# Expert rows of a routed feed-forward layer: 23 blocks of 256 rows, against 16 blocks of 256 and 7 of 128

## The chip, the cores and the metric

The kernel runs on one core of one Trainium2 chip. The metric is the device time of one execution in microseconds (us). Of the kernel before, three executions were timed: 3653.21, 3654.36 and 3658.9 us, median 3654.36.

## What is computed

The input is 2 x 1024 tokens of 512 numbers, all in fp32. The reference normalises the tokens and adds two branches to the input: a sparse attention (16 heads, an indexer that keeps 128 keys for each query) and a mixture of experts. The change concerns the second one:

```
router_probs = softmax(x @ gate_w)                 # 2048 tokens, 8 experts
topk_w, topk_idx = top_k(router_probs, 2)          # each token goes to 2 experts
# rows sorted by expert: 4096 rows in 8 groups of unequal length
h   = silu(ragged_dot(rows, w1)) * ragged_dot(rows, w3)    # 512 -> 1792
out = ragged_dot(h, w2)                                    # 1792 -> 512
# back to the tokens' order, weighted by topk_w, the two added
```

## The kernel before, in words

Each fp32 operand of a product is split into a high and a low part of type fp32r (`_hi`, `_lo`), and each product is three matmuls (`three`, L439): high by high, high by low, low by high. They are the page's lines L441, L442 and L443. For each matmul there is a weight load of 128x128 (PEld in the trace).

Stages by the time of the trace: normalisation, projections and index scores of both batches (up to 814 us), the routing's end on VectorE (`route_end`, L943; up to 832 us), attention of both batches and their output projections (up to 2192 us), the expert stage (2206 to 3604 us), and gathering and mixing (to the end). Between stages all engines meet in a barrier (L434).

In the expert stage the 4096 routed rows lie in DRAM (`xs_d`), sorted by expert; each expert's part is filled up to a multiple of 256 (`BLK`, L34) with rows that nobody reads. How many blocks an expert needs is known only on the chip; 23 blocks (`NBLK`, L35) are enough for every routing, and all 23 are always worked through. `route_end` computes on the chip which expert owns which block (`owner`) and to which row each token goes (`slots`): a chain of small VectorE instructions in which each one waits for the one before (`link`, L900).

A block is 14 chunks (`KM`) of 128 of the expert's 1792 inner columns. For a chunk:

- SyncE (SP) loads a slice of the three weight matrices, 768 KB, into one of 7 buffers (`we`, L482), up to 7 chunks ahead.
- ScalarE (ACT) and VectorE (DVE) split the weights of the two first matrices (`wgu_hi` L850, `wgu_lo` L1017), ACT and GpSimd (POOL) that of the third (`wdn_hi` L860, `wdn_lo` L1506).
- TensorE (PE) multiplies (`up`, L1743): two matrices by four slices of 128 by three, 24 matmuls whose moving operand is the block's rows turned (`xeT`), 256 columns. Then `down_rows` (L1755): for each half of 128 rows three matmuls with a moving operand of 512 columns, 6 in all, added up over the 14 chunks in two PSUM banks. PE runs the `up` of the next chunk ahead of the `down_rows` of this one (`products`, L1765).
- Between the two ACT takes the silu (`sg` L842), DVE multiplies (`hf` L1308), and both split the result (`hT_hi` L844, `hT_lo` L1310).

Once in a block, behind chunk 8 (`NEXT_ROWS`), PE turns the rows of the next block with 8 transposes (`turn_rows`, L1735); ACT and DVE split them (`xeT_hi` L836, `xeT_lo` L1300). At a block's end ACT copies the sums out of PSUM (`ye`, L869) and sends them to DRAM (L871).

Each engine's program for the stage is a loop over blocks, with the 14 chunks written out in its body, and the last block behind it (`pe.Fori(0, NBLK - 1)`, L1777). Semaphore counts are worked out from the block's and the chunk's numbers.

Of the kernel before, what the change touches and what calls it, by code (L numbers as in the profile page):

```python
# [14 lines left out]
P = 128  # L15
# [19 lines left out]
NBLK = (2 * T - NE) // BLK + NE  # L35
ROWS = NBLK * BLK
# [55 lines left out]
def split_group(b, hp, u):  # L92

    each = PER_PAIR - NPE
    return b * PAIRS * each + NPR + hp * each + u * (NT0 + NPR + NT1)

# [12 lines left out]
def build(nc, io):  # L109
# [6 lines left out]
    with ctx:  # L116
# [46 lines left out]
        lim8 = place("lim8", [P, NE])  # L163
        iotab = place("iotab", [P, NBLK])
# [65 lines left out]
        r_cnt = place("r_cnt", [P, NE, NE])  # L230
        r_n = place("r_n", [P, 3, NE])
# [66 lines left out]
        xs_blk = xs_d.rearrange("(k a p) d -> k p a d", p=P, a=2)  # L298
        ys_blk = ys_d.rearrange("(k a p) d -> k p a d", p=P, a=2)
# [166 lines left out]
        def _(sp):  # L466
# [9 lines left out]
            def block_loads(k, expert, chunks, last):  # L476

                for m in chunks:
                    r = m % NWR
                    sp.wait_ge(wgulo_ok.sem, wgulo_ok.at(k * KM + m, NWR))  # L480
                    sp.wait_ge(wdnlo_ok.sem, wdnlo_ok.at(k * KM + m, NWR))
                    sp.dma_start(we[:, r, :], io["we"][expert * KM + m]).then_inc(we_in[r].sem, we_in[r].step)  # L482
                    if m == NWR and not last:
                        sp.wait_ge(xeT_full.sem, xeT_full.at(k * 2 + 1))
                        sp.dma_start(xe[:], xs_blk[k + 1]).then_inc(xe_in.sem, xe_in.step)
# [8 lines left out]
            for b in range(B):  # L494
# [28 lines left out]
            for b in range(B):  # L523
# [50 lines left out]
                if b == B - 1:  # L574

                    expert = sp.value_load(owner[0:1, 0:1], min_val=0, max_val=NE - 1)
                    sp.dma_start(xe[:], xs_blk[0]).then_inc(xe_in.sem, xe_in.step)
                    block_loads(0, expert, range(NWR), False)
# [4 lines left out]
            block_loads(0, expert, range(NWR, KM), False)  # L583
            with sp.Fori(1, NBLK - 1) as k:
                expert = sp.value_load(owner[0:1, bass.ds(k, 1)], min_val=0, max_val=NE - 1)
                block_loads(k, expert, range(KM), False)
            expert = sp.value_load(owner[0:1, NBLK - 1:NBLK], min_val=0, max_val=NE - 1)
            block_loads(NBLK - 1, expert, range(KM), True)
# [14 lines left out]
        def _(act):  # L603
# [229 lines left out]
            def rows_hi(k, halves=(0, 1)):  # L833
                for a in halves:
                    act.wait_ge(xeT_full.sem, xeT_full.at(k * 2 + a))
                    act.activation(xeT[0][:, parity(k), a * P:a * P + P],  # L836
                                               banks[:, a, :].rearrange("p (k t) -> p k t", k=KD), ACT.Copy).then_inc(xehi_ok.sem, xehi_ok.step)

            def inner(k, m):
                c, q = k * KM + m, m % 2  # L840
# [3 lines left out]
                act.activation(hT[0][:, q, :], hf[:, q, :], ACT.Copy).then_inc(hhi_ok.sem, hhi_ok.step)  # L844

            def up_hi(k, m):

                r = (m + 2) % NWR
                act.wait_ge(we_in[r].sem, we_in[r].at(k * (KM // NWR) + (m + 2) // NWR))
                act.activation(wgu[0][:, m % 2, :], we[:, r, 0:2 * D], ACT.Copy).then_inc(wguhi_ok.sem, wguhi_ok.step)  # L850

            def chunks(k, last):
                for m in range(KM):
                    c, q = k * KM + m, m % 2
                    if m:
                        inner(k, m)
                        up_hi(k, m)
# [3 lines left out]
                    if m in (NEXT_ROWS + 1, NEXT_ROWS + 2) and not last:  # L861
                        rows_hi(k + 1, (m - NEXT_ROWS - 1,))
                if not last:
                    inner(k + 1, 0)
                    up_hi(k + 1, 0)
# [3 lines left out]
                act.activation(ye[:], banks[:, 6:8, :], ACT.Copy).then_inc(ye_ok.sem, ye_ok.step)  # L869
                act.wait_ge(ye_ok.sem, ye_ok.at(k))  # L870
                act.dma_start(ys_blk[k], ye[:]).then_inc(ye_out.sem, ye_out.step)  # L871

            rows_hi(0)
            inner(0, 0)
            up_hi(0, 0)
            with act.Fori(0, NBLK - 1) as k:
                chunks(k, False)
            chunks(NBLK - 1, True)
# [11 lines left out]
        def _(dve):  # L890
# [52 lines left out]
            def route_end():  # L943
# [7 lines left out]
                link(dve.tensor_tensor(r_cnt[:], over(src[:, NTT - 1, :].unsqueeze(2), [P, NE, NE]), over(lim8[:].unsqueeze(1), [P, NE, NE]), ALU.is_gt))  # L951
                link(dve.tensor_reduce(r_n[:, 0, :], r_cnt[:], AX.X, ALU.add))
                link(dve.tensor_copy(r_n[:, 1, :], r_n[:, 0, :]))
                at, to, w = 1, 2, 1
                while w < NE:
                    link(dve.tensor_copy(r_n[:, to, 0:w], r_n[:, at, 0:w]))
                    link(dve.tensor_tensor(r_n[:, to, w:], r_n[:, at, w:], r_n[:, at, 0:NE - w], ALU.add))
                    at, to, w = to, at, 2 * w
                link(dve.tensor_tensor(r_ow[:], over(iotab[:].unsqueeze(2), [P, NBLK, NE]), over(r_n[:, at, :].unsqueeze(1), [P, NBLK, NE]), ALU.is_ge))
# [4 lines left out]
                link(dve.tensor_tensor(r_n[:, to, :], r_n[:, at, :], r_n[:, 0, :], ALU.subtract))  # L964
                link(dve.tensor_scalar(r_n[:, to, :], r_n[:, to, :], float(BLK), None, ALU.mult))
                link(dve.tensor_tensor(dst[:], r_rank[:], over(r_n[:, to, :].unsqueeze(1), full), ALU.add))
                link(dve.tensor_tensor(dst[:, 1:, :], dst[:, 1:, :], src[:, 0:NTT - 1, :], ALU.add))
                for k in range(2):
# [328 lines left out]
            def rows_lo(k, halves=(0, 1)):  # L1297
                for a in halves:
                    dve.wait_ge(xehi_ok.sem, xehi_ok.at(k * 2 + a))
                    dve.tensor_tensor(xeT[1][:, parity(k), a * P:a * P + P], banks[:, a, :].rearrange("p (k t) -> p k t", k=KD),  # L1300
                                                  plain(xeT[0][:, parity(k), a * P:a * P + P]), ALU.subtract).then_inc(xelo_ok.sem, xelo_ok.step)

            def chunks(k, last):
                for m in range(KM):
                    c, q = k * KM + m, m % 2
                    dve.wait_ge(silu_ok.sem, silu_ok.at(c))
                    dve.wait_ge(hlo_ok.sem, hlo_ok.at(c, 2))
                    dve.tensor_tensor(hf[:, q, :], banks[:, 2 + q, BLK:2 * BLK], sg[:, q, :], ALU.mult).then_inc(h_ok.sem, h_ok.step)  # L1308
                    dve.wait_ge(hhi_ok.sem, hhi_ok.at(c))
                    dve.tensor_tensor(hT[1][:, q, :], hf[:, q, :], plain(hT[0][:, q, :]), ALU.subtract).then_inc(hlo_ok.sem, hlo_ok.step)  # L1310
                    up_lo(c + 2, (m + 2) % NWR, q)
                    if m in (NEXT_ROWS + 1, NEXT_ROWS + 2) and not last:
                        rows_lo(k + 1, (m - NEXT_ROWS - 1,))

            rows_lo(0)
            with dve.Fori(0, NBLK - 1) as k:
                chunks(k, False)
            chunks(NBLK - 1, True)
# [15 lines left out]
        def _(pool):  # L1334
# [7 lines left out]
            pool.iota(lim8[:], [[BLK, NE]], base=0, channel_multiplier=0, allow_small_or_imprecise_dtypes=True)  # L1342
            pool.iota(iotab[:], [[1, NBLK]], base=0, channel_multiplier=0, allow_small_or_imprecise_dtypes=True).then_inc(rt_pool.sem, rt_pool.step)
# [175 lines left out]
        def _(pe):  # L1519
# [215 lines left out]
            def turn_rows(k):  # L1735
                pe.wait_ge(xe_in.sem, xe_in.at(k))
                for a in range(2):
                    pe.wait_ge(xelo_ok.sem, xelo_ok.at(k * 2 + a, 2))
# [4 lines left out]
            def up(k, m):  # L1743
# [3 lines left out]
                if m == 0:  # L1747
                    pe.wait_ge(xelo_ok.sem, xelo_ok.at(k * 2 + 1))
# [6 lines left out]
            def down_rows(k, m):  # L1755
                q = m % 2
                pe.wait_ge(hlo_ok.sem, hlo_ok.at(k * KM + m))
                pe.wait_ge(wdnlo_ok.sem, wdnlo_ok.at(k * KM + m))
                if m == 0:
                    pe.wait_ge(ye_ok.sem, ye_ok.at(k, 1))  # L1760
                for a in range(2):
# [3 lines left out]
            def products(k, last):  # L1765
# [83 lines left out]
```

## Time and profile before

| what | us |
|---|---|
| timed executions: lowest, median, highest | 3653.21, 3654.36, 3658.9 |
| profiled execution, span from its first to its last instruction | 3660.2 |
| PE busy / weight loads | 3219.4 / 2849.1 |
| DVE / ACT / POOL busy | 2305.4 / 1712.8 / 1439.2 |

The profiled execution is another one than the three timed ones; the page gives its span and nothing that lies around it. Its span is 5.8 us above the median of the three. Busy shares are means over very different stages, so the stage that is changed has to be read by itself, by the views with a window.

### The profile page before, as it was taken

The numbers are of one execution on the slowest core, as the hardware profiler recorded it, in microseconds if no ns is written. First come the engines' busy times: TensorE is split into PE (matmuls) and PEld (weight loads), VectorE is DVE, ScalarE is ACT, GpSimd is POOL, SyncE is SP. The second block draws the span as 40 slices with busy tenths as digits, with TensorE's granted clock in tenths as the row PEclk, the third lists the DMA queues.
The fourth block names the chain that finished last, engine by engine and source line by source line (L and its number), as shares of the span: only waits on it lengthen the run. The fifth ranks groups of instructions, "written<-read, shape, count | busy, mean of one in ns | idle before, by whom it ended". The sixth has DMA issues, their size and how long they took to land.

```text
span 3660.2 us, 61004 instructions
## 1 busy us (share of the span) xinstructions
PE 3219.4 (88%) x19240; PEld 2849.1 (78%) x19240; DVE 2305.4 (63%) x4120; ACT 1712.8 (47%) x3254; POOL 1439.2 (39%) x1130
## 2 busy tenths in 40 slices
PE   5687357658999998999999898999999999999993
PEld 5566245547888886788888778999999999999993
DVE  4799989997888885355655524455554545454544
ACT  3343223334555554255555524555555555555552
POOL 3453223433344443234333323444444444444445
PEclk9898668879999999999999999999999999999997
DMA  6200020021111114300000155555555565655556
GB/s 218 88 13 29 27 81 11 11 77 42 46 50 44 50 44 161 126 28 30 21 32 25 40 194 200 194 204 196 205 192 203 192 206 194 208 192 203 192 201 221
DMA packets 122082, 429.23 MB, mean 117 GB/s; under 512 B 13088, under 2 KB 20256, under 8 KB 119840
## 3 DMA queue, kind: packets, MB, share of 16 engines
q1 hardware_dynamic: 102000, 374.43, 29.8%
q0 software_dynamic: 6848, 29.36, 2.1%
q10 hardware_dynamic: 13168, 24.65, 1.8%
q8 instruction: 30, 0.49, 0.1%
q14 instruction: 36, 0.29, 0.0%
HBM read 353.95 MB, written 74.45 MB: 117 GB/s over the span
## 4 chain that ended last, share of the span: by engine, by line
PE 65%; DVE 18%; issue 10%; ACT 2%; DMA 2%; POOL 1%; DVEq 1%; SPq 0%; POOLq 0%; ACTq 0%
PE banks L441 21%; PE banks L442 20%; PE banks L443 20%; DVE acc L1127 6%; DVE m L988 2%; PE banks L1672 2%; DVE acc L996 1%; DVE PT_lo L1226 1%; DVE turned L1115 1%; DVE probs L1209 1%; DVE scaled L1113 1%; PE banks L1740 1%; DVE turned L1114 1%; POOL ow_lo L1490 1%; DMA g_b<-ys_d,slots 0%
## 5 line engine op out<-in xcount | busy, mean ns | idle before, releaser
L1506 POOL TENSOR_TENSOR wdn_lo<-we,wdn_hi 128x512 fp32r<-128x512 f32 x322 | 571.8, 1776 | 837.4 <-ACT wdn_hi L860 837.4
L441 PE MATMUL banks<-xeT_hi,wgu_hi 128*128 (+1 forms) x2576 | 730.0, 283 | 1.5 <-DVE xeT_lo L1300 1.5
L443 PE MATMUL banks<-xeT_hi,wgu_lo 128*128 (+1 forms) x2576 | 729.6, 283 | 0.0
L442 PE MATMUL banks<-xeT_lo,wgu_hi 128*128 (+1 forms) x2576 | 729.5, 283 | 0.0
L1444 POOL TENSOR_SCALAR probs<-probs,rinv 128x128 f32<-128x128 f32 (+6 forms) x224 | 349.7, 1568 | 686.9 <-DVE rinv L1215 686.9
L1017 DVE TENSOR_TENSOR wgu_lo<-we,wgu_hi 128x1024 fp32r<-128x1024 f32 x324 | 397.1, 1226 | 175.8 <-ACT wgu_hi L850 167.8
L441 PEld LDWEIGHTS banks<-xeT_hi,wgu_hi 128*128 128x128 f32 x2576 | 494.0, 192 | 14.9 <-issue 1.9
L442 PEld LDWEIGHTS banks<-xeT_lo,wgu_hi 128*128 128x128 f32 x2576 | 494.0, 192 | 11.6
L443 PEld LDWEIGHTS banks<-xeT_hi,wgu_lo 128*128 128x128 f32 x2576 | 493.9, 192 | 0.0
L1308 DVE TENSOR_TENSOR hf<-banks,sg 128x256 f32<-128x256 f32 x322 | 136.8, 425 | 373.6 <-ACT sg L842 373.6
L850 ACT ACTIVATE wgu_hi<-we 128x1024 fp32r<-128x1024 f32 x322 | 335.5, 1042 | 0.0
L842 ACT ACTIVATE sg<-banks 128x256 f32<-128x256 f32 x322 | 123.3, 383 | 442.0 <-PE banks L443 441.8
L1127 DVE SCALAR_TENSOR_TENSOR acc<-relu,iw,acc 128x256 f32<-128x256 f32 (+6 forms) x224 | 299.1, 1390 | 10.7 <-ACT relu L699 8.8
L1209 DVE CUSTOM_DVE_ANT_0 probs<-banks,acc 128x128 f32<-128x128 f32 (+7 forms) x256 | 192.1, 750 | 175.9 <-PE banks L443 175.3
L768 ACT ACTIVATE PT_hi<-banks 128x512 fp32r<-128x512 f32 (+3 forms) x384 | 187.7, 489 | 206.1 <-PE banks L1672 205.3
L441 PE MATMUL banks<-wdn_hi,hT_hi 128*128 128x512 f32 x644 | 254.8, 396 | 0.5 <-DVE hT_lo L1310 0.5
L442 PE MATMUL banks<-wdn_lo,hT_hi 128*128 128x512 f32 x644 | 254.5, 395 | 0.0
L441 PE MATMUL banks<-ikT_hi,iqT_hi 128*128 128x512 f32 (+3 forms) x352 | 139.1, 395 | 128.6 <-ACT relu L699 127.3
L443 PE MATMUL banks<-wdn_hi,hT_lo 128*128 128x512 f32 x644 | 250.6, 389 | 0.0
L1226 DVE TENSOR_TENSOR PT_lo<-banks,PT_hi 128x512 fp32r<-128x512 f32 (+3 forms) x384 | 208.1, 550 | 67.2 <-ACT PT_hi L768 66.3
L1310 DVE TENSOR_TENSOR hT_lo<-hf,hT_hi 128x256 fp32r<-128x256 f32 x322 | 137.5, 427 | 155.8 <-ACT hT_hi L844 155.8
L726 ACT ACTIVATE probs<-probs,nmax 128x128 f32<-128x128 f32 (+7 forms) x256 | 198.1, 774 | 66.3 <-DVE nmax L1209 66.2
(250 smaller groups left out, 7868.8 us busy)
## 6 DMA issues: line engine op xcount, KB each, us to landing
we<-in_we SPq DMA_DIRECT2D x324, 768.0 KB, 4.2
oT_d<-oT SPq DMA_DIRECT2D x64, 256.0 KB, 2.1
oT_raw<-oT_d SPq DMA_DIRECT2D x32, 512.0 KB, 3.5
xs_d<-zero SPq DMA_DIRECT2D x23, 512.0 KB, 5.4
xe<-xs_d SPq DMA_DIRECT2D x23, 512.0 KB, 5.6
ys_d<-ye ACTq DMA_DIRECT2D x23, 512.0 KB, 4.7
wh_raw<-in_wh SPq DMA_DIRECT2D x32, 320.0 KB, 2.9
ow_raw<-in_ow SPq DMA_DIRECT2D x32, 256.0 KB, 3.6
```

Of the source, the lines that this page charges most:

```text
L441: pe.matmul(out, left[0], right[0], start=start, stop=False, skip_group_check=True)
L442: pe.matmul(out, left[0], right[1], start=False, stop=False, skip_group_check=True)
L443: return pe.matmul(out, left[1], right[0], start=False, stop=stop, skip_group_check=True)
L726: act.activation(a, a, ACT.Exp, bias=nmax[:, i:i + 1], scale=-1.0, accum_out=row_sum[:, i:i + 1]).then_inc(exps.sem, exps.step)
L768: act.activation(PT[0][:, jj % 3, lo:512], banks[:, shared_bank(u, o), lo:512], ACT.Copy).then_inc(sh_hi.sem, sh_hi.step)
L850: act.activation(wgu[0][:, m % 2, :], we[:, r, 0:2 * D], ACT.Copy).then_inc(wguhi_ok.sem, wguhi_ok.step)
L1017: dve.tensor_tensor(wgu[1][:, q, :], we[:, r, 0:2 * D], plain(wgu[0][:, q, :]), ALU.subtract).then_inc(wgulo_ok.sem, wgulo_ok.step)
L1127: dve.scalar_tensor_tensor(a, relu[:, r, 0:EXT[i]], iw[:, i, bass.ds(h, 1)], a, ALU.mult, ALU.add).then_inc(acc_ok.sem, acc_ok.step)
L1209: dve.tensor_tensor_reduce(probs[:, OFF[i]:OFF[i + 1]], scores_psum(i % 2, EXT[i]), acc[:, OFF[i]:OFF[i + 1]], -SCALE, 3.0e38, ALU.add, AL ...
L1226: dve.tensor_tensor(PT[1][:, jj % 3, lo:512], banks[:, shared_bank(u, o), lo:512], plain(PT[0][:, jj % 3, lo:512]), ALU.subtract).then_inc ...
L1444: pool.tensor_scalar(a, a, rinv[:, i:i + 1], None, ALU.mult).then_inc(p_norm.sem, p_norm.step)
L1506: pool.tensor_tensor(wdn[1][:, 1 - q, :], we[:, (m + 1) % NWR, 2 * D:], plain(wdn[0][:, 1 - q, :]), ALU.subtract).then_inc(wdnlo_ok.sem, w ...
```

## The change

The unit of an expert's part becomes 128 rows. At most 39 units are needed (`UNITS`), in 16 blocks of two units and 7 blocks of one: again 23 blocks. An expert's units are taken from the pairs first, and what is left over, from the single ones; which unit lies where is worked out in `route_end`. The order of the blocks is fixed: seven groups of pair, pair, single, then two pairs. In a single block the `up` matmuls have 128 columns in place of 256, `down_rows` has 3 matmuls in place of 6, there are 4 transposes in place of 8, and the ACT and DVE instructions on the rows have half the columns. Weights are loaded and split in all 23 blocks as before. The loops of PE, ACT, DVE and SP now go over groups, with three blocks written out in the body, and have 7 passes; POOL's still goes over blocks. The core of the diff:

```diff
-NBLK = (2 * T - NE) // BLK + NE
-ROWS = NBLK * BLK
+UNITS = (2 * T - NE) // P + NE
+NPAIR = T // P
+NSINGLE = UNITS - 2 * NPAIR
+NBLK = NPAIR + NSINGLE
+ROWS = UNITS * P
+UNITS_MAX = T // P
...
+GROUP = (2, 2, 1)
+GROUP_TILES = sum(GROUP)
+GROUPS = NSINGLE
+TAIL = NPAIR - 2 * NSINGLE
+def block_number(it, j):
+    return it * len(GROUP) + j
+def following(it, j):
+    return (it, j + 1) if j + 1 < len(GROUP) else (it + 1, 0)
...
-            def block_loads(k, expert, chunks, last):
+            def block_rows(it, j):
+                if GROUP[j] == 2:
+                    sp.dma_start(xe[:], xs_pair[it * 2 + j]).then_inc(xe_in.sem, xe_in.step)
+                else:
+                    sp.dma_start(xe[:, 0, :], xs_one[it]).then_inc(xe_in.sem, xe_in.step)
...
-                    with sp.Fori(0, NBLK) as k:
-                        sp.dma_start(xs_blk[k], zero[:]).then_inc(zero_out.sem, zero_out.step)
+                    with sp.Fori(0, NPAIR) as k:
+                        sp.dma_start(xs_pair[k], zero[:]).then_inc(zero_out.sem, zero_out.step)
+                    with sp.Fori(0, NSINGLE) as k:
+                        sp.dma_start(xs_one[k], zero[:, 0, :]).then_inc(zero_out.sem, zero_out.step)
...
-                act.activation(sg[:, q, :], banks[:, 2 + q, 0:BLK], ACT.Silu).then_inc(silu_ok.sem, silu_ok.step)
+                act.activation(sg[:, q, 0:n], banks[:, 2 + q, 0:n], ACT.Silu).then_inc(silu_ok.sem, silu_ok.step)
...
-            with act.Fori(0, NBLK - 1) as k:
-                chunks(k, False)
-            chunks(NBLK - 1, True)
+            with act.Fori(0, GROUPS) as it:
+                for j in range(len(GROUP)):
+                    chunks(it, j, False)
+            for j in range(TAIL):
+                chunks(GROUPS, j, j == TAIL - 1)
...
+                link(dve.tensor_tensor(r_x[:], r_n[:, at], r_n[:, 0], ALU.subtract))
+                link(dve.tensor_scalar(r_x[:, 0, :], r_x[:, 0, :], float(NPAIR), None, ALU.min))
...
+                link(dve.tensor_tensor(r_ge[:], dst[:], over(r_lim[:].unsqueeze(1), full), ALU.is_ge))
+                link(dve.tensor_tensor(r_ge[:], r_ge[:], over(r_far[:].unsqueeze(1), full), ALU.mult))
+                link(dve.tensor_tensor(dst[:], dst[:], r_ge[:], ALU.add))
...
-                        last = three(pe, banks[:, 2 + q, w * BLK:w * BLK + BLK], cut(wgu, slice(None), q, slice(w * D + c * P, w * D + c * P + P)),
-                                     cut(xeT, slice(None), at(half + c)), c == 0, c == KD - 1)
+                        last = three(pe, banks[:, 2 + q, w * BLK:w * BLK + n], cut(wgu, slice(None), q, slice(w * D + c * P, w * D + c * P + P)),
+                                     cut(xeT, slice(None), at(half + c), slice(0, n)), c == 0, c == KD - 1)
...
-                for a in range(2):
+                for a in range(GROUP[j]):
                     last = three(pe, banks[:, 6 + a, :], cut(hT, slice(None), q, slice(a * P, a * P + P)), cut(wdn, slice(None), q), m == 0, m == KM - 1)
...
-            with pe.Fori(0, NBLK - 1) as k:
-                products(k, False)
-            products(NBLK - 1, True)
+            with pe.Fori(0, GROUPS) as it:
+                for j in range(len(GROUP)):
+                    products(it, j, False)
+            for j in range(TAIL):
+                products(GROUPS, j, j == TAIL - 1)
```

PE, at the end of the loop's body before: the last chunk's `down_rows` of a block, the branch back, and the `up` that follows (`hT` are the rows between the two layers, `wdn` the third matrix; a row's last figure is the moving operand's shape).

```order
L443 MATMUL banks<-xeT_hi,wgu_lo 128x256
L441 MATMUL banks<-wdn_hi,hT_hi 128x512 [waits wdnlo_ok,hlo_ok]
L442 MATMUL banks<-wdn_lo,hT_hi 128x512
L443 MATMUL banks<-wdn_hi,hT_lo 128x512
L441 MATMUL banks<-wdn_hi,hT_hi 128x512
L442 MATMUL banks<-wdn_lo,hT_hi 128x512
L443 MATMUL banks<-wdn_hi,hT_lo 128x512
L1777 REGISTER_ALU
L1777 COMPARE_AND_BRANCH
```

PE now, inside a single block, from one chunk to the next:

```order
L475 MATMUL banks<-xeT_hi,wgu_lo 128x128
L473 MATMUL banks<-wdn_hi,hT_hi 128x512 [waits wdnlo_ok,hlo_ok]
L474 MATMUL banks<-wdn_lo,hT_hi 128x512
L475 MATMUL banks<-wdn_hi,hT_lo 128x512
L1829 REGISTER_ALU
L473 MATMUL banks<-xeT_hi,wgu_hi 128x128 [waits h_ok,wgulo_ok]
```

Six `down_rows` matmuls of 512 columns became three, and the `up` matmuls have 128 columns; their number, 24, and the semaphores waited for are the same. Between PE's loop entry and the branch back there were 467 rows in such a listing (weight loads not counted), and there are 1328 now; on ACT 90 and 259, on DVE 66 and 194, on SP 50 and 146.

DVE in `route_end` now, the piece in which `slots` are worked out (`r_b` holds each token's place within its expert, `r_lim`, `r_far` and `r_x` the offsets of the expert's pairs and singles):

```order
L1039 TENSOR_SCALAR r_x<-r_x 128x8
L1041 COPY r_b<-r_rank 128x128
L1042 TENSOR_TENSOR r_b<-r_b,r_a 128x120
L1043 TENSOR_TENSOR r_ge<-r_b,r_lim 128x128
L1044 TENSOR_TENSOR r_ge<-r_ge,r_far 128x128
L1045 TENSOR_TENSOR r_b<-r_b,r_ge 128x128
L1046 TENSOR_TENSOR r_b<-r_b,r_x 128x128
L1048 TENSOR_TENSOR r_mk<-r_oh,r_b 128x128
```

Where two instructions of 128 columns stood (L966 and L967 of before) six stand now. From the count of blocks (L951 of before) to `slots` the chain had 22 instructions and has 39.

## Rows read from the trace of the kernel before

**Rows 1.** Busy time by engine in one stretch: PE, PEld, DVE, ACT, POOL; clock, DMA share, GB/s.
```profile
2310.00:2371.00 61.00, 61.00 (x435) 57.34 (x434) 30.70 (x45) 34.16 (x61) 24.83 (x14) 1.00 0.59 200
```

**Rows 2.** The chain that ended last, expert stage: start, us, what (two blocks' transposes).
```profile
2373.97 0.87 PE banks L1740 x8
2434.49 0.87 PE banks L1740 x8
```

**Rows 3.** Timeline of PE, end of an `up` and start of a `down_rows`: start, us, engine, line.
```profile
2372.30 0.28 PE L443 MATMUL banks<-xeT_hi,wgu_lo 128*128 x1
2372.42 0.40 PE L441 MATMUL banks<-wdn_hi,hT_hi 128*128 128x512 f32 x1
2372.65 0.40 PE L442 MATMUL banks<-wdn_lo,hT_hi 128*128 128x512 f32 x1
```

**Rows 4.** Timeline of PE, attention stage: matmuls of 128 columns, first, second, twelfth.
```profile
1956.21 0.23 PE L441 MATMUL banks<-wh_hi,ckvT_hi 128*128 128x128 f32 x1
1956.27 0.27 PE L442 MATMUL banks<-wh_lo,ckvT_hi 128*128 128x128 f32 x1
...
1957.38 0.28 PE L443 MATMUL banks<-wh_hi,ckvT_lo 128*128 128x128 f32 x1
```

**Rows 5.** Timeline of one chunk in the expert stage, PE, ACT, DVE.
```profile
2601.72 0.40 PE L441 MATMUL banks<-wdn_hi,hT_hi 128*128 128x512 f32 x1
2601.92 0.38 ACT L842 ACTIVATE sg<-banks 128x256 f32<-128x256 f32 x1 [1.50 <-PE banks L443]
...
2604.07 0.62 ACT L860 ACTIVATE wdn_hi<-we 128x512 fp32r<-128x512 f32 x1
2604.19 1.22 DVE L1017 TENSOR_TENSOR wgu_lo<-we,wgu_hi 128x1024 fp32r<-128x1024 f32 x1 [0.52 <-ACT wgu_hi L850]
...
2605.98 0.40 PE L441 MATMUL banks<-wdn_hi,hT_hi 128*128 128x512 f32 x1
```

**Rows 6.** Groups by shape, ACT, 2290 to 3560 us: count, busy us, mean ns, idle before.
```profile
L850 ACT ACTIVATE wgu_hi<-we 128x1024 fp32r<-128x1024 f32 x294 | 306.3, 1042 | 0.0
...
L836 ACT ACTIVATE xeT_hi<-banks 128x512 f32 x42 | 24.3, 578 | 0.0
```

**Rows 7.** Busy time by engine, stretch with the highest DMA rate, columns as in rows 1.
```profile
50.00:60.00 10.00, 5.29 (x30) 4.80 (x29) 4.02 (x16) 4.71 (x20) 8.26 (x30) 0.83 1.04 386
```

**Rows 8.** Timeline of the routing's end: DVE's chain and PE behind the barrier.
```profile
826.83 0.23 DVE L951 TENSOR_TENSOR r_cnt<-r_a,lim 128x64 f32<-128x64 f32 x1
...
830.12 0.17 DVE L965 TENSOR_SCALAR r_n<-r_n 128x8 f32<-128x8 f32 x1
830.33 0.29 DVE L966 TENSOR_TENSOR r_b<-r_rank,r_n 128x128 f32<-128x128 f32 x1
830.65 0.28 DVE L967 TENSOR_TENSOR r_b<-r_b,r_a 128x120 f32<-128x120 f32 x1
...
832.26 0.18 DVE L971 CAST slots<-r_sl 128x32 int32<-128x32 f32 x1
...
832.56 0.80 PE L441 MATMUL banks<-ckvT_hi,wh_hi 128*128 128x512 f32 x1 [18.97 <-DVEq L436]
```

**Rows 9.** DMA, 2215 to 2280 us: instruction queue q8: packets, MB, share of 16 engines.
```profile
q8 instruction: 4, 0.07, 0.4%
```

**Rows 10.** DMA issues of the page: count, KB each, us to landing.
```profile
we<-in_we SPq DMA_DIRECT2D x324, 768.0 KB, 4.2
ident<-in_ident SPq DMA_DIRECT2D x1, 64.0 KB, 1.8
```

**Rows 11.** Busy time by engine, stretch of attention, columns as in rows 1.
```profile
1708.00:1712.00 4.00, 4.00 (x38) 4.00 (x37) 1.75 (x5) 2.16 (x5) 0.00 (x0) 1.00 0.00 0
```

**Rows 12.** Busy time in a stretch, columns as in rows 1 (expert stage's start).
```profile
2210.00:2212.00 2.00, 2.00 (x9) 2.00 (x10) 0.00 (x0) 0.38 (x1) 0.00 (x0) 0.50 0.78 271
```

**Rows 13.** Timeline of PE in the stretch of rows 12, matmuls of 256 columns.
```profile
2210.52 0.41 PE L443 MATMUL banks<-xeT_hi,wgu_lo 128*128 128x256 f32 x1
2210.73 0.41 PE L441 MATMUL banks<-xeT_hi,wgu_hi 128*128 128x256 f32 x1
```

More of the change, by code:

```diff
@@ L162, in build @@
         iota8 = place("iota8", [P, NE])
[L163 to L164 removed]
+        limits = place("limits", [P, UNITS_MAX])
+        iotab = place("iotab", [P, NPAIR])
         BATCH = cursor[0]
@@ L574, in _ @@
                 if b == B - 1:
-                    expert = sp.value_load(owner[0:1, 0:1], min_val=0, max_val=NE - 1)
-                    sp.dma_start(xe[:], xs_blk[0]).then_inc(xe_in.sem, xe_in.step)
-                    block_loads(0, expert, range(NWR), False)
+                    expert = block_owner(0, 0)
+                    block_rows(0, 0)
+                    block_loads(0, 0, expert, range(NWR), False)
                 if b < B - 1:
@@ L581, in _ @@
                 barrier(sp, 5 + 2 * b)
[L583 to L588, printed above, removed]
+            block_loads(0, 0, expert, range(NWR, KM), False)
+            for j in range(1, len(GROUP)):
+                block_loads(0, j, block_owner(0, j), range(KM), False)
+            with sp.Fori(1, GROUPS) as it:
+                for j in range(len(GROUP)):
+                    block_loads(it, j, block_owner(it, j), range(KM), False)
+            for j in range(TAIL):
+                block_loads(GROUPS, j, block_owner(GROUPS, j), range(KM), j == TAIL - 1)
             for m in range(2):
@@ L960, in route_end @@
+                link(dve.scalar_tensor_tensor(r_x[:, 1, :], r_x[:, 0, :], -2.0, r_x[:, 1, :], ALU.mult, ALU.add))
+                for lo, n, ends in ((0, NPAIR, 0), (NPAIR, NSINGLE, 1)):
+                    link(dve.tensor_tensor(r_ow[:, lo:lo + n], over(iotab[:, 0:n].unsqueeze(2), [P, n, NE]),
+                                           over(r_end[:, ends, :].unsqueeze(1), [P, n, NE]), ALU.is_ge))
                 link(dve.tensor_reduce(r_of[:], r_ow[:], AX.X, ALU.add))
@@ L1294, in _, with tile_lo @@
                 barrier(dve, 5 + 2 * b)
[L1297 to L1303, printed above, removed]
+            def tile_lo(it, j, a):
+                half = parity(block_number(it, j))
+                dve.wait_ge(xehi_ok.sem, xehi_ok.at(first_tile(it, j) + a))
+                dve.tensor_tensor(xeT[1][:, half, a * P:a * P + P], banks[:, a, :].rearrange("p (k t) -> p k t", k=KD),
+                                              plain(xeT[0][:, half, a * P:a * P + P]), ALU.subtract).then_inc(xelo_ok.sem, xelo_ok.step)
@@ L1309, in chunks @@
                     dve.wait_ge(hhi_ok.sem, hhi_ok.at(c))
[L1310 removed]
+                    dve.tensor_tensor(hT[1][:, q, 0:n], hf[:, q, 0:n], plain(hT[0][:, q, 0:n]), ALU.subtract).then_inc(hlo_ok.sem, hlo_ok.step)
                     up_lo(c + 2, (m + 2) % NWR, q)
[L1312 to L1313 removed]
@@ L1315, in _ @@
[L1315 to L1318, printed above, removed]
+                    if not last and 0 < m - NEXT_ROWS <= GROUP[after[1]]:
+                        tile_lo(*after, m - NEXT_ROWS - 1)
+            for a in range(GROUP[0]):
+                tile_lo(0, 0, a)
+            with dve.Fori(0, GROUPS) as it:
+                for j in range(len(GROUP)):
+                    chunks(it, j, False)
+            for j in range(TAIL):
+                chunks(GROUPS, j, j == TAIL - 1)
@@ L1753, in up, with down_rows @@
                 last.then_inc(gu_full.sem, gu_full.step)
[L1755 to L1758, printed above, removed]
+            def down_rows(it, j, m):
+                c, q = block_number(it, j) * KM + m, m % 2
+                pe.wait_ge(hlo_ok.sem, hlo_ok.at(c))
+                pe.wait_ge(wdnlo_ok.sem, wdnlo_ok.at(c))
                 if m == 0:
-                    pe.wait_ge(ye_ok.sem, ye_ok.at(k, 1))
-                for a in range(2):
+                    pe.wait_ge(ye_ok.sem, ye_ok.at(block_number(it, j), 1))
+                for a in range(GROUP[j]):
@@ L1780, in _ @@
+            for j in range(TAIL):
+                products(GROUPS, j, j == TAIL - 1)
             barrier(pe, 8)
```

151 lines of the change are left out of this document (93 added, 58 removed).

## The prediction

> **What bounds the kernel now.** The change touches two places, the expert stage and the routing's end, so I read the views of these stretches and not the page's shares. First the busy time by engine in a stretch of the expert stage [rows 1]: PE is busy 61.00 of 61.00 us at a granted clock of 1.00, which is 2.4 GHz; ACT, the next, 34.16. The reader is to see that only PE is full and that the DMA share is 0.59 at 200 GB/s. Then the chain that ended last [rows 2]: it runs through PE's matmuls alone there, and the transposes return every 2434.49 - 2373.97 = 60.52 us, in 23 blocks. One group of 8 transposes takes 0.87 us [rows 2]. A chunk is the time from one `down_rows` to the next, 2605.98 - 2601.72 = 4.26 us [rows 5]; 14 chunks and the transposes make 60.5, which is the block. So in this stage a microsecond less of PE's issue is a microsecond less of the kernel, until another engine's chain gets longer than PE's chunk.
>
> What counts on PE is the spacing of starts, since recorded durations overlap. A matmul of 256 columns follows the one before after 2372.42 - 2372.30 = 0.12 us, one of 512 after 2372.65 - 2372.42 = 0.23 [rows 3]. With 0.232 for the latter, 6 of them take 1.39 us, and the 24 `up` matmuls the remaining 4.26 - 1.39 = 2.87, 0.1196 each.
>
> **The change, part by part.**
>
> *`up` with 128 columns.* The expert stage has no fp32r matmul of 128 columns; the nearest rows are the value projections of attention, three matmuls per product with a weight load for each, as here. From the second to the twelfth there are ten spacings in 1957.38 - 1956.27 = 1.11 us: 0.111 each, at a full clock. The first to the second is 0.06 [rows 4]: behind wider matmuls one narrow matmul finds its weights loaded already. So 24 take 23 x 0.111 + 0.06 = 2.61 us, against 2.87: 0.26 saved. Half the columns save a tenth of the time. Bounds: 0.12, the spacing of 256 columns, if nothing is saved, and 0.87 / 8 = 0.109, the transposes' [rows 2]. I take 0.111, the row that has the same operands' types and the same weight loads.
>
> By the Trainium skill, in "TensorE: Matmul & The Clock Gate", section "Back-to-back issue gap", a sustained stream of weight load and matmul at 128 columns runs at about 81 ns each; an estimate by that is 24 x 0.081 = 1.94 us for an `up`, and with it the sum would come out at about 3500 us. The trace differs with its 111 ns, and the measurement decides.
>
> *`down_rows` with 3 in place of 6.* 3 x 0.232 = 0.70 us saved per chunk [rows 3].
>
> Per chunk 0.26 + 0.70 = 0.96 us are saved, and 3.30 remain. There are 7 x 14 = 98 such chunks: **94.1 us**.
>
> *Transposes.* Seven blocks have 4 in place of 8: 28 x 0.109 = **3.1 us** [rows 2].
>
> *Does PE stay the bound?* Weights are loaded and split for 23 blocks as before, now in 3.30 us per chunk where the block is single. In rows 5 a chunk's chain on ACT goes from `sg` at 2601.92 to the end of `wdn_hi` at 2604.07 + 0.62 = 2604.69: 2.77 us, before any of it gets shorter. From 1042 ns at 1024 columns [rows 6] and 0.62 us at 512 [rows 5], 128 columns less are 0.10 us less; `sg`, `hf` and `hT_hi` have them, so about 2.45. With one `xeT_hi` of 0.58 [rows 6], which two chunks of the fourteen carry, it is 3.0. DVE ends `wgu_lo` for the chunk after next at 2604.19 + 1.22 = 2605.41 [rows 5], 3.5 us after `sg`, so 3.7 after the end of the `up` (`sg` starts 0.2 behind it). PE wants it after a `down_rows`, an `up` and a `down_rows`: 0.70 + 2.61 + 0.70 = 4.01. It fits unshortened, with 0.3 to spare, and with 0.6 if the row instructions get shorter. I cost all of this at nothing; the cover is this 0.3 to 0.6, and where it is gone PE waits for `wgu_lo`, a few tenths in a chunk.
>
> The loads need 768 KB in 3.30 us, 238 GB/s where they had 200 [rows 1]; another stretch has 386 [rows 7]. SP runs up to 7 chunks ahead, some 23 us, and a load lands after 4.2 [rows 10]: nothing. The zero fill of `xs_d` is 7 x 256 KB shorter, 1.8 MB of the stretch with 386 GB/s [rows 7], at most 4.8 us; PE works on projections beside it there, and goes on behind it, so nothing. `ye` is shorter 7 times and POOL's table longer, both beside PE: nothing.
>
> *Routing.* `route_end` lies on the path: PE waits 18.97 us at the barrier behind it [rows 8]. From the count of blocks to `slots` the 22 instructions take from 826.83 to 832.26 + 0.18, 5.6 us. There are 39 now. A step of 8 columns follows the one before after 830.33 - 830.12 = 0.21 us, one of 128 after 0.32 [rows 8]. Of the 17 added, 11 are of 8 columns (2.3 us), four work on all tokens (1.3 us, the copy among them), a second reduction and a second comparison add 0.5, less what the first comparison loses: **+4.0 us**, all of it in the open, because the whole chain is serial and the barrier is behind it.
>
> *Longer loop bodies.* PE's body grows from 467 to 1328 rows, and the branch back is taken 6 times. In the old loop the branch costs nothing: the block of 60.52 us is fully explained by matmuls. Queue q8 brought 4 packets of some 16 KB while PE went through its first block [rows 9], and after 2280 us the DMA view has none for twenty blocks: the body of one block is kept and not fetched again. By the rows' ratio three blocks are 1328 / 467 x 4 = 11 packets, and whether so many are kept, no row shows. If not, the branch back waits for a fetch. Its price lies between 0 and what a transfer takes in this stage, 4.2 us; 64 KB alone land after 1.8 [rows 10]. I take 1.0 for each: the nearer row, less what PE has still queued when its sequencer reaches the branch. **+6 us**, bounds 0 and 6 x 4.2 = 25. ACT's, DVE's and SP's bodies grow too, to 259, 194 and 146 rows; attention's loop has 196 on DVE without a gap, and I put ACT's into the same bounds.
>
> The rule that speaks against the change is in the Trainium skill, "Runtime: NRT & Kernel Launch", section "Instruction fetch mechanics": PE holds 128 KiB of instructions in blocks of 16 KiB, and a taken branch to what is not held waits for a DMA. An estimate by it is that 11 blocks are not held, so all 6 branches wait.
>
> *Sum.* -94.1 - 3.1 + 4.0 + 6 = -87 us. Against the profiled execution's 3660.2 us that is 3573; against the median of the timed runs, 3654.4, which lies 5.8 below the profiled one, **3567 us**.
>
> **The rivals.**
>
> *The branch back waits in full.* Each of the six costs 4.2 us in place of 1.0: 3567 + 19 = 3586. For it speaks the body's size, against it that PE's queue covers part and that a 64 KB load takes 1.8. It decides if a gap of over 2 us stands before the `up` that follows a single block.
>
> *Narrow matmuls cost what wide ones do.* If the spacing stays at 0.12, 0.26 x 98 = 25 us go: 3592. Against it speak rows 4, for it that 128 and 256 columns are already so near.
>
> *The time follows the columns.* From 0.232 at 512 and 0.12 at 256 a line leads to 0.064 at 128, and the 0.06 in rows 4 has such a value once. Then `up` takes 1.5 us and PE's chunk 2.2, less than ACT's chain of 2.45, which would set the chunk: (4.26 - 2.45) x 98 = 177 us, 3654 - 177 - 3 + 10 = 3484. Against it stand the ten spacings of 0.111.
>
> *Slower: PE's clock falls in the single blocks.* At the stage's start, when PE had been idle at the barrier, the granted clock is 0.50, 1.2 GHz [rows 12], and 256 columns take 2210.73 - 2210.52 = 0.21 us [rows 13], 1.75 times as long. If all of a single block ran so, a chunk would take 3.30 x 1.75 = 5.8 us, 1.5 more than now: 98 x 1.5 = 147 us lost, 3654 + 147 + 10 - 3 = 3808. It decides if the clock is at the lower level for more than 0.96 / (5.8 - 3.3) = 0.4 of the single blocks. Against it: in attention a stretch with 38 matmuls in 4.00 us, 0.105 us each, so mostly narrow ones, is at 1.00 [rows 11], and PE has no gap in the single blocks in which it would idle.
>
> *It doesn't do what it says.* The numbers of blocks and matmuls are fixed in the program, whatever the routing on the chip gives, so this is nearly excluded; it would leave 3654 to 3658.
>
> **How the numbers follow.** Forecast 0.75, the branch in full 0.12, no gain from narrow matmuls 0.06, time by columns 0.02, clock 0.03, no effect 0.02. The forecast's own range goes from no cost at the branch and a spacing of 0.109 (3567 - 6 - 5 = 3556) to a branch of 2 us (3573). With the second case, up to 3587, 0.85 or so lie inside, so the range is **3556 to 3588**. About 0.2%, 7 us, is what a measurement of this kernel can tell from no change. Faster by more than that: 0.95; within it 0.02; slower 0.03.
>
> **What would show it.** In the changed profile's chain the transposes should come 60.5 us apart behind pairs and about 47 behind a single block, with 0.111 between matmuls of 128 columns and PE idle for nothing else. DVE's chain from the count to `slots` should take 9.6 us. Queue q8 should show packets in each pass if the body isn't kept. I am wrong if PE waits for `wgu_lo` or `hT_lo` in each chunk of a single block, if the clock there is below 1.00, or if the gap at the branch is above 2 us.

## The result and the profile after

The changed kernel takes 3601.07 us (median of 4 runs, 3600.27 to 3603.94), the kernel before 3656.63 on the same chip (3653.21 to 3659.57): a ratio of 0.9845, 95% interval 0.9831 to 0.9859. That is 55.6 us less, where 87 were forecast, and the time lies above the range, by 13 us. The profiled execution took 3600.53 us, its span is 3598.7.

Three of the four terms can be read off. The routing's chain on DVE, start, us and what, first and last row:

```profile
823.09 0.29 DVE L1009 TENSOR_TENSOR r_cnt<-r_a,limits 128x128 f32<-128x128 f32 x1
...
832.62 0.18 DVE L1050 CAST slots<-r_sl 128x32 int32<-128x32 f32 x1
```

From 823.09 to 832.62 + 0.18 it takes 9.7 us where it took 5.6 [rows 8]: +4.1, the forecast's +4.0.

The timeline of PE over one chunk of a single block (the trace gives no shape for the `up` matmuls inside the loop, narrow or wide; the ones here are of 128 columns):

```profile
2371.61 0.44 PE L473 MATMUL banks<-wdn_hi,hT_hi 128*128 128x512 f32 x1
2371.89 0.40 PE L474 MATMUL banks<-wdn_lo,hT_hi 128*128 128x512 f32 x1
2372.12 0.40 PE L475 MATMUL banks<-wdn_hi,hT_lo 128*128 128x512 f32 x1
2372.36 0.22 PE L473 MATMUL banks<-xeT_hi,wgu_hi 128*128 x1
2372.41 0.28 PE L474 MATMUL banks<-xeT_lo,wgu_hi 128*128 x1
2372.53 0.28 PE L475 MATMUL banks<-xeT_hi,wgu_lo 128*128 x1
...
2374.87 0.28 PE L475 MATMUL banks<-xeT_hi,wgu_lo 128*128 x1
2374.99 0.44 PE L473 MATMUL banks<-wdn_hi,hT_hi 128*128 128x512 f32 x1
```

The chunk takes 2374.99 - 2371.61 = 3.38 us, against 4.26 in a pair [rows 5]. The narrow matmuls have their 0.111, and the second follows the first after 0.05, near the 0.06 of [rows 4]. But the first wide matmul behind them is followed after 2371.89 - 2371.61 = 0.28 in place of 0.23 [rows 3]: what is saved at one edge is given back at the other. Forecast was 3.30, so 0.08 x 98 = 7.8 us of the gain are missing.

The larger part is at the branch back, at which PE goes from a single block to the pair of the next group. The timeline of PE there, first of six (in brackets the idle time and the releaser that the trace infers):

```profile
2382.45 0.39 PE L475 MATMUL banks<-wdn_hi,hT_lo 128*128 128x512 f32 x1
2386.57 0.38 PE L473 MATMUL banks<-xeT_hi,wgu_hi 128*128 x1 [3.74 <-DVE wgu_lo L1096]
```

PE is idle for 3.74 us; the other five gaps are 3.14, 3.71, 2.86, 3.67 and 2.94. The waits of 2290 to 3500 us (who waits, for whom, us in total, times, longest) have them twice, for the matmuls and for the weight loads:

```profile
PE banks L473 <- DVE wgu_lo L1096: 20.1, 6, 3.7
PEld banks L473 <- issue: 22.6, 6, 4.2
```

The two rows name different causes. DVE's `wgu_lo` that the first one means ran from 2384.53 to 2385.76 and is for the chunk after; the one that this `up` needs had ended at 2381.72. "issue" says that the engine waited for nothing that the profile shows.

Behind the gap the clock is at its lower level. Busy time in three stretches, columns as in rows 1:

```profile
2370.00:2382.00 12.00, 12.00 (x98) 11.59 (x98) 7.20 (x11) 7.49 (x15) 6.38 (x4) 1.00 0.67 224
2387.60:2390.90 3.30, 3.30 (x18) 3.30 (x17) 0.00 (x0) 0.00 (x0) 0.35 (x1) 0.50 0.92 285
2908.00:2915.00 7.00, 7.00 (x53) 6.75 (x54) 2.08 (x3) 2.90 (x5) 2.36 (x2) 1.00 0.78 266
```

In the single block the granted clock is 1.00; after five of the six gaps it is 0.50 (1.2 GHz) for a while, after the one at 2905 (2.86 us) it stays at 1.00. The last chunk of a group with its branch takes 9.06, 8.17, 8.89, 6.69, 8.92 and 8.27 us. The seventh group ends without a branch, since what follows is written out: 3.57. The sum of the six differences from 3.57, with 0.43 us that two following chunks lose, is 29.0 us, where 6 were forecast. 29.0 - 6 + 7.8 = 31 is the miss.

The queue that brings PE's instructions, on the page (packets, MB, share):

```profile
q8 instruction: 112, 1.84, 0.2%
```

The page of before has 30. That this queue is PE's shows below, where it is the one that grows when PE's program alone is lengthened. The DMA view of 2290 to 3480 us:

```profile
q8 instruction: 81, 1.33, 0.4%
```

These are 81 packets of 16 KB where before had none: the body of three blocks is fetched anew in each pass.

### The profile page after: what moved, and what is told of

Same layout as the page of the kernel before. It is cut to its first block, busy times and chain, and to the rows that moved or that the text cites. A ratio compares the mean times of both kernels' runs of the same rounds, so it can differ in the third digit from the quotient of the medians.

```text
span 3598.7 us, 59921 instructions
## 1 busy us (share of the span) xinstructions
PE 3130.1 (87%) x18918; PEld 2770.7 (77%) x18918; DVE 2279.1 (63%) x4130; ACT 1686.1 (47%) x3247; POOL 1436.5 (40%) x1130
## 4 chain that ended last, share of the span: by engine, by line
PE 64%; DVE 18%; issue 11%; ACT 2%; DMA 2%; POOL 2%; DVEq 1%; SPq 0%; POOLq 0%; ACTq 0%
PE banks L473 21%; PE banks L474 20%; PE banks L475 20%; DVE acc L1206 6%; DVE m L1067 2%; PE banks L1755 2%; DVE acc L1075 1%; DVE PT_lo L1305 1%; DVE turned L1194 1%; DVE probs L1288 1%; DVE scaled L1192 1%; POOL ow_lo L1573 1%; DVE turned L1193 1%; PE banks L1823 1%; POOL g_a L1597 0%
## 5 line engine op out<-in xcount | busy, mean ns | idle before, releaser
L473 PE MATMUL banks<-xeT_hi,wgu_hi 128*128 (+1 forms) x2576 | 723.2, 281 | 21.6 <-DVE wgu_lo L1096 20.1
L1388 DVE TENSOR_TENSOR hf<-banks,sg 128x256 f32<-128x256 f32 (+1 forms) x322 | 123.9, 385 | 340.2 <-ACT sg L890 340.2
L890 ACT ACTIVATE sg<-banks 128x256 f32<-128x256 f32 (+1 forms) x322 | 113.1, 351 | 424.0 <-PE banks L475 423.9
L473 PE MATMUL banks<-wdn_hi,hT_hi 128*128 128x512 f32 x546 | 221.5, 406 | 0.5 <-DVE hT_lo L1390 0.5
L1390 DVE TENSOR_TENSOR hT_lo<-hf,hT_hi 128x256 fp32r<-128x256 f32 (+1 forms) x322 | 126.2, 392 | 145.3 <-ACT hT_hi L892 145.3
L474 PE MATMUL banks<-wdn_lo,hT_hi 128*128 128x512 f32 x546 | 216.1, 396 | 0.0
L475 PE MATMUL banks<-wdn_hi,hT_lo 128*128 128x512 f32 x546 | 213.4, 391 | 0.0
```

The source lines that it names most:

```text
L473: pe.matmul(out, left[0], right[0], start=start, stop=False, skip_group_check=True)
L474: pe.matmul(out, left[0], right[1], start=False, stop=False, skip_group_check=True)
L475: return pe.matmul(out, left[1], right[0], start=False, stop=stop, skip_group_check=True)
```

## The experiments

PE's body of one block is 57 KB by the size of the built programs, so two blocks are 114; that of the changed kernel is about 165. Each kernel was timed against the kernel before on its own chip.

**Without the branch.** On PE alone:

```diff
-            with pe.Fori(0, GROUPS) as it:
+            for it in range(GROUPS):
                 for j in range(len(GROUP)):
                     products(it, j, False)
```

> The changed kernel with PE's part of the expert stage written out in full: no loop and no branch on PE there, the same matmuls in the same order; ACT, DVE, POOL and SP keep their loops. Theory A (PE's sequencer waits for its own instructions at the branch back, and the clock falls after the gap): the six passages from a single block to a pair cost some 29 us now; without a branch each goes as the seventh, 3.6 us for the last chunk of the group, PE has no gap of about 3 us before the up of the pair, and the time is 3601 - 29 = 3572 us (3568 to 3578). Queue q8 then brings each block's instructions once, some 4 packets per block, hidden. Rival B (PE waits there for DVE's wgu_lo, or ACT is late behind ye, as the trace's releaser says): the gaps stay, 3601 us within 4. Rival C (the long bodies of ACT, DVE or SP wait for instructions): the gaps stay as in B.

Measured: 3573.68 us (before 3658.11), ratio 0.9768, interval 0.9752 to 0.9785. At the place of the first gap (columns as in rows 1):

```profile
2377.00:2388.00 11.00, 11.00 (x84) 10.47 (x84) 5.65 (x9) 6.52 (x14) 4.87 (x3) 1.00 0.75 247
```

No gap of PE is left between the first chunk and the tail, the clock stays at 1.00, and each group's last chunk takes 3.57 us. Queue q8 has 71 packets between 2290 and 3480 us, all hidden: here fetching in sequence costs nothing, fetching behind a branch does. The bodies of ACT, DVE and SP are as long as in the changed kernel and cost nothing. Theory A holds; B and C fall.

**Two loops.** `block_number` becomes `it + j * NPAIR`, `GROUP = (2, 1)`, and on ACT, DVE and PE (SP likewise):

```diff
-            with pe.Fori(0, GROUPS) as it:
-                for j in range(len(GROUP)):
-                    products(it, j, False)
-            for j in range(TAIL):
-                products(GROUPS, j, j == TAIL - 1)
+            for j, n in ((0, NPAIR), (1, NSINGLE)):
+                with pe.Fori(0, n - 1) as it:
+                    products(it, j, False)
+                products(n - 1, j, j == 1)
```

> The changed kernel with two loops in place of one: first 16 pairs, then 7 single blocks, each loop's body one block on every engine, the last of each written out behind it. The matmuls are the same in number and size. Theory A: PE's bodies are some 57 and 50 KB, as the one of the kernel before that was kept, so no branch waits: 3601 - 29 = 3572 us (3568 to 3578), single blocks' chunks still 3.38 us. Rival B (the passage from a single block to a pair costs, whatever the branch): there is no such passage left, so also about 3572. Rival D (a branch behind a single block costs because narrow matmuls leave PE's queue less to cover it with): six branches behind single blocks remain, each some 3 to 5 us, so about 3600.

Measured: 3570.07 us, ratio 0.9757, interval 0.9740 to 0.9773: faster than both kernels. DMA view of 2290 to 3480 us:

```profile
q8 instruction: 7, 0.11, 0.0%
```

Six come at 3137 to 3220 us, where the code goes on from one loop to the other, and one at 3476, behind the second; the loops bring none. No wait of PE is left, a chunk of a single block takes 3.38. D falls: branches behind single blocks cost nothing where the body is kept.

**Long bodies without narrow blocks.** The kernel before, on PE alone (for three; for two likewise):

```diff
-            with pe.Fori(0, NBLK - 1) as k:
-                products(k, False)
+            with pe.Fori(0, (NBLK - 1) // 3) as it:
+                for j in range(3):
+                    products(it * 3 + j, False)
+            for k in range((NBLK - 1) // 3 * 3, NBLK - 1):
+                products(k, False)
```

> The kernel before (23 blocks of 256 rows, no narrow matmuls, old routing), PE's loop body alone lengthened to three blocks: 7 passes, 6 branches taken, two blocks written out behind. PE's body is then about 171 KB, as long as the changed kernel's. Theory A: 6 branches at 3.1 to 5.5 us, +29 us on 3656.6, so 3686 (3675 to 3692), gaps of about 3 us on PE at each third block's end and more packets on queue q8. Rivals B, C and D: no single block, no long body elsewhere, so 3656.6 within 4.

> The kernel before, PE's loop body of two blocks: 11 passes, 10 branches taken, about 114 KB of PE instructions, some 7 to 8 packets. Theory A with a store that keeps about 8 packets: no gap, 3656.6 within 4, no packets on q8 after the second pass. Theory A with a smaller store: 10 branches at some 4.9 us, +49, 3705. Rivals B, C and D: 3656.6 within 4.

Measured: 3668.75 us with three (ratio 1.0028, interval 1.0017 to 1.0039), 3670.07 with two (1.0029, 1.0017 to 1.0040). The waits of both, 2290 to 3500 us:

```profile
PE banks L441 <- issue: 8.7, 6, 1.9
```

```profile
PE banks L441 <- issue: 10.4, 10, 1.3
```

Both numbers expected were wrong. A long body does cost something in the kernel before (B to D expected nothing), and two blocks are already too long to be kept, by the DMA view of 2290 to 3480 us of the body of two:

```profile
q8 instruction: 88, 1.44, 0.5%
```

But a branch costs 1.2 us with two blocks and 1.8 with three, not 4.9, and the clock stays at 1.00. Something made the same fetch dearer in the changed kernel.

It shows in the order of transfers. First the changed kernel. SP's issue of a weight load in the timeline:

```profile
2379.72 0.33 SPq L527 DMA_DIRECT2D we<-in_we  x1
```

The DMA view of 2380.6 to 2383.6 us (busy tenths in 40 slices; q1 brings SP's loads, and 0.79 MB is this one):

```profile
DMA  0997990052099775899599599799945606301520
...
q1 hardware_dynamic: 141, 0.79, 74.1%
```

The DMA view of 2383.6 to 2383.8 us:

```profile
q8 instruction: 1, 0.02, 30.0%
```

The load goes out 3.12 us before PE runs dry (its last matmul ends) at 2382.84, its burst lasts until 2383.5, and only then, at 2383.7, the instruction packet starts. In all six passages the load is issued at -3.12 us, counted from the moment at which PE runs dry, its last packet starts at +0.58 to +0.67, and the instruction packet starts near that end, at +0.04 to +0.96: three times behind it, three times up to 0.6 us ahead of it. PE goes on 2.75 to 2.91 us behind the instruction packet. Now the body of two: SP's issue and PE's gap in the timeline:

```profile
2329.73 0.33 SPq L482 DMA_DIRECT2D we<-in_we  x1
...
2334.33 0.39 PE L443 MATMUL banks<-wdn_hi,hT_lo 128*128 128x512 f32 x1
2335.53 0.38 PE L441 MATMUL banks<-xeT_hi,wgu_hi 128*128 128x256 f32 x1 [0.80 <-issue]
```

Here the load goes out 4.99 us before PE runs dry at 2334.72, and the packet starts 1.8 us before that (the DMA view of 2332.8 to 2333.0 has it). PE goes on 2.6 us behind it. So from the packet on the fetch takes about the same, 2.6 to 2.9 us; what differs may be whether a weight load stands in front. By the Trainium skill, "DMA: Bandwidth & Descriptors", section "Queues, rings and completion order", each DMA engine takes its rings in turn but drains a whole packet of many descriptors before it changes over. An instruction packet that starts near the burst's end agrees with that, but the trace does not say on which DMA engine a packet ran. The next four kernels test whether the load is the cause.

**The load held back.** In the changed kernel, on SP:

```diff
+                    hold = m == NWR - 1 and j == 0 and not (isinstance(it, int) and it == 0)
+                    if hold:
+                        behind = in_register(sp, gu_full.at(c - m + 1))
...
+                    if hold:
+                        sp.wait_ge(gu_full.sem, behind)
                     sp.dma_start(we[:, r, :], io["we"][expert * KM + m]).then_inc(we_in[r].sem, we_in[r].step)
```

> The changed kernel, all loops as they are, with one wait more on SP: in the first block of a group (but the very first) the load of the seventh chunk's weights goes out only when PE has finished the second up of that block, that is behind PE's branch back. In the changed kernel this load is issued 3.12 us before PE runs dry, in all six passages, and the q8 packet that PE waits for starts only where its burst ends, 0.04 to 0.96 us after PE ran dry; PE starts again 2.75 to 2.91 us behind that packet. Theory A2 (the fetch of the branch's target queues behind the weight load): with the burst out of the way the packet goes out some 2.5 us earlier, the gap falls from 2.9 to 3.7 us to under 1 us, the clock stays at 1.00, and the time is 3573 to 3580 us. Theory A1 (the fetch alone costs that much, and the load only happens to be there): the gaps stay, 3601 within 4. Theory B (PE waits for DVE's wgu_lo there): the gaps stay, or grow with the later load, 3601 or more.

Measured: 3583.44 us (before 3658.13), ratio 0.9792, interval 0.9776 to 0.9809: one wait more makes the changed kernel 17.6 us faster by the medians, and 19 by the two ratios (0.9845 and 0.9792), each to the kernel before measured beside it. The packet now starts 1.3 to 1.6 us before PE runs dry; the gap at the first branch is

```profile
2385.69 0.39 PE L475 MATMUL banks<-wdn_hi,hT_lo 128*128 128x512 f32 x1
2387.50 0.38 PE L473 MATMUL banks<-xeT_hi,wgu_hi 128*128 x1 [1.43 <-issue]
```

and the DMA view of 2384.6 to 2385.0 us has its packet:

```profile
q8 instruction: 1, 0.02, 15.0%
```

The six gaps are 1.16 to 1.60 us, the clock stays at 1.00, and the last chunks take 4.99 to 5.43 us: 1.65 each above 3.57, 9.9 in all. Of the 29.0 us this is the fetch itself; the other 19.1 came from the load in front, by longer gaps (20.1 - 8.4 = 11.7) and by what PE loses behind them, put down to the clock (7.4). A2 holds in its mechanism; its sizes were missed, with gaps above the 1 us it expected and a time 3 us above its 3573 to 3580. With the load in no one's way the trace also names no engine for five of the six gaps; for one it still names a DVE instruction.

> The kernel before with PE's body of two blocks (3670 us, ten gaps of 0.8 to 1.3 us), with the same wait on SP in every block but the first: the load of the seventh chunk's weights goes out behind PE's second up of the block. There the load is issued 4.99 us before PE runs dry and its burst ends with the q8 packet, 1.3 to 1.8 us before PE runs dry. Theory A2: without the burst ahead the packet goes out earlier and PE's queue covers the fetch in full: no gap, 3658 us within 4. Theory A1: ten gaps as before, 3670.

The same wait in the kernel with a body of two: 3668.66 us, ratio 1.0033 (1.0022 to 1.0045), ten gaps of 0.76 to 1.14, packets at -1.65 to -1.94. A2's number was wrong: the packet had hardly been held up there to begin with (on the mean -1.64 without the wait and -1.83 with it), and PE has 1.3 to 1.9 us of work left when the packet starts, which does not cover the fetch.

> The kernel before with PE's body of two blocks, the same load made later by less: in every block but the first it waits for ACT's wdn_hi for the block's first chunk, which ends 2.8 us before PE runs dry, so that its burst stands where it stood in the changed kernel, or a little later. Theory A2: the q8 packet starts about 0.9 to 1.3 us after PE ran dry, ten gaps of 3.7 to 4.2 us with the clock at 0.50 for a while behind each, some 4.5 us more per branch than now: 3670 + 45 = 3715 (3700 to 3725), of which the gaps are about 29 us and the clock the rest. Theory A1: 3670 within 4.

Here the condition was `wdnhi_ok.at(k * KM)`. Measured: 3670.26 us, ratio 1.0035 (1.0023 to 1.0046), gaps of 0.80 to 1.17. It missed its aim, the 3715 us that A2 expected: the load went out at -2.62 us and its burst began at -1.7, in nine of ten passages just behind the packet at about -1.85. So a load that comes behind the packet does not delay it. Hence a fourth, in which the burst stands in front:

```diff
+                    hold = m == NWR - 1 and not (isinstance(k, int) and k == 0)
+                    if hold:
+                        behind = in_register(sp, wguhi_ok.at(k * KM + 1))
...
+                    if hold:
+                        sp.wait_ge(wguhi_ok.sem, behind)
```

> The kernel before with PE's body of two blocks (3670 us), the load of the seventh chunk's weights held until ACT's wgu_hi for the block's second chunk, which ends 3.4 us before PE runs dry. In the run with the shorter hold the burst began 1.7 us before PE ran dry, just behind the q8 packet at -1.85, and so could not be in its way. Now the load should be issued some 3.1 us before PE runs dry, as in the changed kernel, and its burst should stand from -2.2 to +0.8 across the moment at which the fetch is asked for. Theory A2 (the fetch queues behind a weight load that is under way): the q8 packets move from -1.8 to between 0 and +1, the ten gaps grow from 1.0 to 2.8 to 3.8 us, and the clock falls behind some of them: 3670 + 10 x (2.3 + 0 to 1.8) = 3693 to 3711. Theory A1 (narrow blocks, not the load, made the gaps long): gaps of 1.0 us, 3670 within 4.

Measured: 3693.63 us (before 3657.15), ratio 1.0096, interval 1.0079 to 1.0112. SP's issue and PE's first gap in the timeline:

```profile
2330.35 0.33 SPq L487 DMA_DIRECT2D we<-in_we  x1
...
2333.10 0.39 PE L443 MATMUL banks<-wdn_hi,hT_lo 128*128 128x512 f32 x1
2336.41 0.38 PE L441 MATMUL banks<-xeT_hi,wgu_hi 128*128 128x256 f32 x1 [2.92 <-DVE wgu_lo L1022]
```

The packet, in the DMA view of 2333.7 to 2333.9 us:

```profile
q8 instruction: 1, 0.02, 30.0%
```

The waits, 2290 to 3500 us:

```profile
PE banks L441 <- DVE wgu_lo L1022: 26.1, 10, 3.0
```

The load goes out 3.14 us before PE runs dry at 2333.49, the packets start at -0.30 to +0.34, where they started at -1.83 to -1.27. One load per block, moved by 1.85 us by one wait more, makes ten gaps of 2.30 to 2.95 us out of ten of about 1.0, in a kernel without a narrow matmul. The clock falls to 0.50 behind five of them. And the trace again blames DVE's `wgu_lo`, which here, too, only happened to end within the gap. A2 holds: the time is at the lower end of its range, packets and gaps came somewhat earlier and shorter than it expected, and A1's 3670 is excluded.

**How long a body is kept.** The kernel before, body of one block, with `up` in 10 of 14 chunks issued in halves of 128 columns; this changes the sums of `up`, and only instructions and transfers are read from it.

> The kernel before, PE's body still one block, but in 10 of its 14 chunks each matmul of up is issued as two of 128 columns, 240 matmuls more: PE's body grows from some 57 to some 88 KB, which lies between the body that was kept (57) and the one that was fetched anew in each pass (114). Only the packets of queue q8 and the gaps count here; the time grows by the narrow matmuls, 23 x 10 x about 2.5 us, to some 4230 us. If 88 KB are kept: no q8 packets between the second pass and the last block, no gap at the branch. If not: some 6 packets in each pass and a gap of 0.8 us or more at each of 22 branches.

Measured: one execution, 4225.03 us. DMA view of 2400 to 3900 us:

```profile
q8 instruction: 1, 0.02, 0.0%
```

A body of 88 KB is kept, and no branch has a gap. The Trainium skill, "Runtime: NRT & Kernel Launch", section "Instruction fetch mechanics", gives PE 128 KiB and calls a branch out of the current two blocks a stall: here bodies of 57 and 88 KB ran without a fetch, and 114 KB, still below 128, were fetched in each pass. The measurement decides. The chunks with 48 narrow matmuls take 6.69 to 6.76 us against 4.26; 48 x 0.111 + 1.39 is 6.72, so a narrow matmul costs 0.111 with no discount on the whole.

## Why the prediction was wrong

*`up` with 128 columns* was right in its price, 0.111, and wrong in the discount for the first one, which comes back at the next wide matmul: 0.88 us saved per chunk, not 0.96, so 86.2 and not 94.1 us. *`down_rows`*, *transposes* (a chunk with four is 0.43 us longer, one with eight 0.88, so 3.1 for seven blocks) and *routing* (+4.1) came as forecast. *Does PE stay the bound?* Yes: with the branch written out PE waits for no engine, and the longer bodies of ACT, DVE and SP cost nothing.

**The step that failed is "Longer loop bodies"**, at 1.0 us for each of six branches. Its mechanism was right, that a body of this length is not kept and that the branch then waits for a fetch less what PE has queued. Read from the chunks in the traces, such a branch by itself costs 1.2 to 1.3 us behind wide blocks with a body of two, 1.7 with one of three, and 1.65 behind a single block. That is 20 to 70% above the 1.0 and explains 9.9 - 6 = 4 of the 23 us by which the term was short. The other 19 us are what the step left out, namely what else is on the DMA engines at that moment: a fetch that finds a 768 KB load under way starts 1.4 to 2.6 us later. And the clock fell behind five of the six gaps, which cost 7.4 / 5 or some 1.5 us each time. In this kernel's rhythm the load met the fetch in every one of six passages, so a branch cost 4.8 us. The upper bound, 4.2 for each branch, held for the gaps themselves (2.9 to 3.7 us); it left out what PE loses behind a gap, (29.0 - 20.1) / 6 = 1.5 on the mean, and so lay below the 4.8. A gap above 2 us at the branch is one of the signs of being wrong that the prediction names.

The rival *"The branch back waits in full"* was the nearest and its sign was the right one: gaps above 2 us before the `up` behind a single block. Its 4.2 us were still less than the 29.0 / 6 = 4.8 measured, and it lacked the 7.8 us of the chunks: with both it comes to 3586 + 4 + 8 = 3598, near the 3601. *Narrow matmuls cost what wide ones do* and *the time follows the columns* fall by the spacing. *PE's clock falls in the single blocks* falls as put, at 1.00 there; the clock fell behind the gaps instead. The sum with the measured terms: -86.2 - 3.1 + 4.1 + 29.0 = -56.2, against -55.6 measured; without the 29.0 it is -85.2, and the kernel without the branch measured 3573.68 - 3658.11 = -84.4.

Left open: in the body of three a first packet comes 4.3 us before PE runs dry and a second at -1.03 to -1.90; what the first one is was not tried, nor why a branch costs more there than with two blocks. Which DMA engine an instruction packet has to wait for does not show. Nor is it settled what decides whether the clock falls: behind gaps of 2.30 and 2.39 us it fell, behind others of 2.39, 2.67 and 2.92 it did not.

## What to carry to other kernels

Keep the loop body of an engine that sets the time within what it keeps (here 88 KB on PE were kept, 114 not), and cut a mixed sequence into one loop per kind rather than into one long body: the same work took 3570 us in two loops and 3601 in one. Where a long body can't be avoided, see what the DMA queues do when the branch comes: here the fetch went out late where a load was already under way, and one wait that holds that load back gave 17.6 us. Where two rows of a trace name different causes for one gap, look whether the named instruction is the one the waiting engine needs.

## What was not expected of the hardware

A weight load of 768 KB moved by 1.85 us in time changes PE's gap at a branch from about 1.0 to between 2.30 and 2.95 us, and the instruction packet moves by as much as the gap grows (1.6 us on the mean). The start of the last 16 KB instruction packet before PE goes on and PE's next matmul lie 2.6 to 3.2 us apart in every run with a gap, in the changed kernel as in the one before. A wide matmul behind narrow ones is followed 0.05 us later than usual (0.28 for 0.23 us), which cancels the early start of the second narrow one behind wide ones (0.05 for 0.111).
